# Graph attention on one core: the transposes leave the DMA queue; TensorE turns three heads, VectorE blocks and plain DMAs the fourth

## The chip, the cores and the metric

One core of a Trainium2 chip. The metric is the device time of one execution in microseconds; the kernel before was run three times, and one more execution was profiled.

## The reference

A graph attention layer with a layer norm ahead of it and a residual, 2048 nodes, 256 features, 4 heads of width 256, everything f32:

```python
h = jnp.maximum(_layernorm(x, axis=-1), 0.0)          # x: (2048, 256)
ht = (h @ W).reshape(N, 4, 256).transpose(1, 0, 2)    # W: (256, 1024)
src = jnp.einsum('hnd,hd->hn', ht, a_src)
dst = jnp.einsum('hnd,hd->hn', ht, a_dst)
e = jax.nn.leaky_relu(src[:, :, None] + dst[:, None, :], 0.01) + adj_mat[None]   # adj: (2048, 2048)
att = jax.nn.softmax(e, axis=-1)
h_prime = jnp.einsum('hij,hjd->hid', att, ht)
out = x + h_prime.mean(axis=0)
```

## The kernel before

**Start.** x, W and a are loaded; VectorE and ScalarE do the layer norm in four batches of 512 rows; TensorE turns h, and multiplies it by W for one block of 128 nodes after the other (`h_times_w`, L312, 12 matmuls of 512 columns each). Every product that wants f32 accuracy is made of f16 parts: a value is split into a scaled f16 "hi" and the f16 remainder "lo", and three products hi x hi, hi x lo, lo x hi are added. `hi_ht` (ScalarE, L431) and `lo_ht` (VectorE, L616) split the product into `ht`, through `tp`, two PSUM buffers of 128 x 1024 f32. `dst` goes through DRAM and comes back spread over all partitions as `dst_rows`; `src` becomes a column.

**Main stage.** 16 tiles t of 128 target nodes, and in each 4 heads h. For one (t, h):

1. `leaky` (ScalarE, L443): e = leaky(dst_rows + src), 128 x 2048 f32.
2. `scores` (VectorE, L644): adds the adjacency tile and finds the negated row maximum.
3. `exp` (ScalarE, L451): exponential, with the row sum.
4. The weights must be transposed, so that the 2048 source nodes lie on partitions in 16 chunks. Two ways exist. "By rows": `hi_rows` (ScalarE L467, for head 0 VectorE L658) and `lo_rows` (VectorE L664) split the rows into f16 parts in one of three slots of `rows16`, and `turn` (SyncE, L211) sends each part through a transposing DMA into `wt`. "By TensorE": `transpose_head` (L324) turns 16 blocks of 128 x 128 f32 into the two `tp` buffers, `hi_head` (ScalarE, L459) and `lo_head` (VectorE, L651) split each half into `wt`. Heads 0 to 2 always go by rows, head 3 by rows in every third tile and by TensorE in the eleven others.
5. `weighted_sum` (TensorE, L345): 16 chunks x 3 products = 48 matmuls of 256 columns into a PSUM bank of the head.
6. `output` (VectorE, L684): scales by the inverse row sum and adds to `x_out`; after the fourth head SyncE stores it.

**Order.** Each engine runs one queue in the order written by hand, and the engines meet only at semaphores. TensorE: `weighted_sum` of heads 0, 1, 2, 3 of each tile, with `transpose_head` behind head 0. SyncE's queue holds the transposing DMAs, the adjacency load two tiles ahead (L197), the store of tile t-2 (L205) and the load of x (L201). `e` has one buffer per head, `wt` one per head with its hi and lo part; the next tile's `hi` may write `wt` only when the sums that read it are done (`sums_done`). The sums of (t, h) wait until `output` (t-1, h) has emptied the bank (`acc_step`).

Of the kernel before, what the change touches and what calls it, by code (L numbers as in the profile page):

```python
# [5 lines left out]
ALU = mybir.AluOpType  # L6
# [22 lines left out]
def gat_layer(nc, x, adj, W, a, out):  # L29
# [6 lines left out]
    ROW_SLOTS = 3  # L36
# [5 lines left out]
    TURN_INC = 2 * 16  # L42
    assert HEADS == 4 and KC == 2 and D == F and N == 2048

    def by_rows(t, h):

        return h < HEADS - 1 or t % 3 == 2

    row_heads = [(t, h) for t in range(TILES) for h in range(HEADS) if by_rows(t, h)]

    def slot(t, h):
        return row_heads.index((t, h)) % ROW_SLOTS

    def turn_count(t, h):

        return row_heads.index((t, h)) // ROW_SLOTS + 1

    ctx = ExitStack()
    with ctx:
# [12 lines left out]
        rows16 = sb("rows16", [P, ROW_SLOTS, 2, N], F16)  # L72
# [22 lines left out]
        def two_heads(h):  # L95
# [9 lines left out]
        a_sb = rows16[:, 0].rearrange("p x n -> p (x n)").bitcast(F32).rearrange("p (h s d) -> p h s d", h=HEADS, s=2)  # L105
        hT16_places = [rows16[:, h].rearrange("p x n -> p (x n)").rearrange("p (b x k j) -> p b x k j", b=2, x=2, k=KC)
                       for h in (1, 2)]
        w_scale = scales[:, 0:1]
# [44 lines left out]
        hi_of_rows, lo_of_rows, turned = [  # L153
            [sem(f"{what}{u}") for u in range(ROW_SLOTS)] for what in ("hi_of_rows", "lo_of_rows", "turned")]
# [16 lines left out]
        def heads_before(t, h):  # L171

            return HEADS * t + h

        def weights(t, h):

            return wt[:, h]

        def group(t, half):

            return TILES + 2 * sum(not by_rows(s, HEADS - 1) for s in range(t)) + half

        def half_head(t, part, half):
            return weights(t, HEADS - 1)[:, part, HALF * half:HALF * (half + 1)].rearrange("p c i -> p (c i)")
# [9 lines left out]
        def _(sp):  # L194
# [68 lines left out]
        def _(pe):  # L263
# [54 lines left out]
            def transpose_half(t, half):  # L318
                g = group(t, half)
                pe.wait_ge(exp_done, HEADS * (t + 1))  # L320
                pe.wait_ge(lo_of_group, g - 1)
                for b in range(HALF):
                    c = HALF * half + b
                    last = pe.transpose(tp[:, g % 2, b * P:(b + 1) * P], e[:, HEADS - 1, c * P:(c + 1) * P],  # L324
                                        ident[:, :])
                last.then_inc(group_in_tp, 1)

            def transpose_head(t):
                transpose_half(t, 0)
                transpose_half(t, 1)  # L330

            def weighted_sum(t, h):
                if t == 0:
                    pe.wait_ge(src_ready, 1)
                else:
                    pe.wait_ge(acc_step, heads_before(t - 1, h) + 1)
                if by_rows(t, h):
                    pe.wait_ge(turned[slot(t, h)], TURN_INC * turn_count(t, h))
                for c in range(TILES):
                    if t == 0 and h == 0:  # L340
                        pe.wait_ge(lo_of_group, c + 1)
                    if not by_rows(t, h) and c % HALF == 0:
                        pe.wait_ge(lo_of_group, group(t, c // HALF) + 1)
                    for w_part, ht_part in ((0, 0), (0, 1), (1, 0)):
                        last = pe.matmul(f_ps[:, h, 0:D], weights(t, h)[:, w_part, c, :],  # L345
# [37 lines left out]
            weighted_sum(0, 0)  # L383
            weighted_sum(0, 1)
            transpose_head(0)
            weighted_sum(0, 2)
            weighted_sum(0, 3)
            for t in range(1, TILES):
                weighted_sum(t, 0)
                if not by_rows(t, HEADS - 1):  # L390
                    transpose_head(t)
                for h in range(1, HEADS):
                    weighted_sum(t, h)

        @block.scalar
        def _(act):
# [36 lines left out]
            def leaky(t, h):  # L433
# [20 lines left out]
            def hi_head(t):  # L454
                wait(act, sums_done, heads_before(t - 1, HEADS - 1) + 1)
                for half in range(2):
                    g = group(t, half)
                    act.wait_ge(group_in_tp, g + 1)
                    nc.scalar.activation(half_head(t, 0, half), tp[:, g % 2, :], ACT.Copy,  # L459
                                         scale=W_SCALE).then_inc(hi_of_group, 1)  # L460

            def hi_rows(t, h):
                act.wait_ge(exp_done, HEADS * t + h + 1)
                wait(act, turned[slot(t, h)], TURN_INC * (turn_count(t, h) - 1))
                if t == 0 and h == 2:
                    act.wait_ge(group_in_tp, TILES)
                nc.scalar.activation(rows16[:, slot(t, h), 0], e[:, h, :], ACT.Copy, scale=W_SCALE).then_inc(  # L467
                    hi_of_rows[slot(t, h)], 1)
# [38 lines left out]
            hi_rows(0, 0)  # L507
# [271 lines left out]
```

## Time and profile before

| | us |
|---|---|
| median of 3 runs | 445.27 |
| lowest, highest | 441.3, 447.7 |
| profiled execution | 442.51 |
| its span, first to last instruction | 440.7 |
| TensorE busy | 421.0 (96%) |
| VectorE busy | 380.7 (86%) |
| ScalarE busy | 378.8 (86%) |
| packets of the DMA queue of SyncE, share of 16 engines' span | 94.4% |

Busy time is the union of an engine's instructions. PE is TensorE's matmul side, PEld its weight loads, DVE is VectorE, ACT ScalarE, SPq SyncE's queue of DMA issues. The matmuls of a pipelined stream overlap in the records, so the mean length of one is longer than the pace of the stream. Each idle time is put down to what released the engine.

### The profile page before, as it was taken

What the parts mean: (1) busy time and instruction counts of PE and PEld (TensorE: products, weight loads), DVE (VectorE), ACT (ScalarE), POOL (GpSimd) and SP (SyncE); (2) the same over time, 40 slices, a digit from 0 to 9 for tenths busy, and PEclk for the clock granted to TensorE, in tenths of its full rate; (3) what the DMA queues carried; (4) which work ended last, traced back from release to release, by engine and by line L of the source; (5) the groups of instructions that cost most, each with busy time, mean ns of one, the idle gap of its engine ahead of it and who ended that gap; (6) DMA issues with size and microseconds to landing.
All of it is one profiled execution on the core that took longest, in us unless ns stands there. A gap on an engine that the chain in (4) does not pass through costs nothing.

```text
span 440.7 us, 8443 instructions
## 1 busy us (share of the span) xinstructions
PE 421.0 (96%) x3584; PEld 352.9 (80%) x3584; DVE 380.7 (86%) x431; ACT 378.8 (86%) x306; POOL 0.7 (0%) x6
## 2 busy tenths in 40 slices
PE   7889988799999999999999998999998899999997
PEld 6544435699888989888989887989887788988896
DVE  3997489899999999999989899998989979999820
ACT  5466799899999999999898999898999889899610
POOL 0000000000000000000000000000000000000000
PEclk9999999899999999999999999999999999999999
DMA  8600659999999999999999999999999999999950
GB/s 266 237 0 3 271 159 156 271 169 217 180 232 205 194 231 196 248 207 219 186 227 211 234 188 233 208 225 191 216 198 240 186 217 187 241 206 194 198 103 12
DMA packets 230742, 85.53 MB, mean 194 GB/s; under 512 B 221601, under 2 KB 227745, under 8 KB 228017
## 3 DMA queue, kind: packets, MB, share of 16 engines
q1 hardware_dynamic: 230560, 84.98, 94.4%
q8 instruction: 28, 0.46, 0.4%
q14 instruction: 10, 0.07, 0.0%
q10 hardware_dynamic: 144, 0.01, 0.0%
HBM read 27.27 MB, written 2.13 MB: 67 GB/s over the span
## 4 chain that ended last, share of the span: by engine, by line
PE 80%; DMA 7%; DVE 6%; ACT 5%; SPq 1%; issue 0%
PE f_ps L345 71%; DMA wt<-rows 5%; PE tp L324 4%; PE tp L312 4%; DMA wt<-in_x_dram 2%; ACT ht L431 2%; ACT e L451 1%; ACT e L443 1%; PE f_ps L288 1%; DVE ht L616 1%; DVE stats L561 1%; SPq L211 1%; ACT rows L467 1%; DVE e L600 1%; DVE e L644 1%; DVE adj_sb L592 1%
## 5 line engine op out<-in xcount | busy, mean ns | idle before, releaser
L345 PE MATMUL f_ps<-ht,wt 128*128 128x256 f16 x3072 | 340.1, 273 | 7.8 <-DMA wt<-rows 5.5
L345 PEld LDWEIGHTS f_ps<-ht,wt 128*128 128x128 f16 x3072 | 300.9, 98 | 45.2 <-issue 4.2
L644 DVE CUSTOM_DVE_ANT_0 e<-e,adj_sb 128x2048 f32<-128x2048 f32 x64 | 146.2, 2284 | 4.6 <-ACT e L443 1.9
L664 DVE SCALAR_TENSOR_TENSOR rows<-e,rows 128x2048 f16<-128x2048 f32 x53 | 121.4, 2291 | 16.4 <-ACT rows L467 15.6
L451 ACT ACTIVATE e<-e,neg_max 128x2048 f32<-128x2048 f32 x64 | 127.5, 1992 | 1.2 <-DVE neg_max L644 1.2
L443 ACT ACTIVATE e<-dst_rows,src_col 128x2048 f32<-128x2048 f32 x64 | 127.5, 1992 | 0.6 <-DMA dst_rows<-dst_dram 0.6
L467 ACT ACTIVATE rows<-e 128x2048 f16<-128x2048 f32 x38 | 72.6, 1912 | 2.7 <-DMA wt<-rows 1.4
L312 PE MATMUL tp<-adj_sb,rows 128*128 128x512 f16 x192 | 43.3, 379 | 6.1 <-DVE ht L616 5.2
L312 PEld LDWEIGHTS tp<-adj_sb,rows 128*128 128x128 f16 x192 | 17.9, 98 | 30.0 <-DVE ht L616 8.7
L684 DVE SCALAR_TENSOR_TENSOR x_out<-f_ps,row_inv,x_out 128x256 f32<-128x256 f32 x64 | 30.6, 478 | 12.1 <-PE f_ps L345 11.8
L459 ACT ACTIVATE wt<-tp 128x1024 f16<-128x1024 f32 x22 | 21.3, 1018 | 19.7 <-PE tp L324 19.7
L651 DVE SCALAR_TENSOR_TENSOR wt<-tp,wt 128x1024 f16<-128x1024 f32 x22 | 25.9, 1217 | 6.5 <-ACT wt L459 6.5
L431 ACT ACTIVATE ht<-tp 128x1024 f16<-128x1024 f32 x16 | 16.3, 1021 | 11.7 <-PE tp L312 11.5
L616 DVE SCALAR_TENSOR_TENSOR ht<-tp,ht 128x1024 f16<-128x1024 f32 x16 | 19.5, 1221 | 7.0 <-ACT ht L431 6.9
L324 PE MATMUL tp<-ident,e 128*128 128x128 f32 x176 | 21.0, 273 | 0.0
L324 PEld LDWEIGHTS tp<-ident,e 128*128 128x128 f32 x176 | 19.6, 140 | 0.1
L658 DVE TENSOR_SCALAR rows<-e 128x2048 f16<-128x2048 f32 x15 | 18.3, 1222 | 0.0
L451 ACT ACTIVATION_READ_ACCUMULATOR e<-e,neg_max 128x1 f32 x64 | 12.1, 190 | 0.0
L561 DVE BATCH_NORM_STATS2 stats<-wt 128x6 f32<-128x256 f32 x16 | 5.7, 414 | 6.7 <-DMA wt<-in_x_dram 6.7
L356 PE MATMUL tp<-ident 128*128 128x256 f16 x66 | 9.8, 320 | 1.5 <-POOL ident L259 1.5
L356 PEld LDWEIGHTS tp<-ident 128*128 128x128 f16 x66 | 7.5, 115 | 3.3 <-POOL ident L259 1.5
L405 ACT ACTIVATE wt<-wt,shift,rstd 128x256 f32<-128x256 f32 x16 | 8.3, 588 | 0.2 <-DVE shift L579 0.2
(52 smaller groups left out, 69.1 us busy)
## 6 DMA issues: line engine op xcount, KB each, us to landing
adj_sb<-in_adj_dram SPq DMA_DIRECT2D x16, 1024.0 KB, 6.4
dst_rows<-dst_dram SPq DMA_DIRECT2D x4, 1024.0 KB, 7.9
x_out<-in_x_dram SPq DMA_DIRECT2D x16, 128.0 KB, 3.0
out_dram<-x_out SPq DMA_DIRECT2D x16, 128.0 KB, 2.7
wt<-rows SPq DMA_TRANSPOSE x106, 4.9
wt<-in_x_dram SPq DMA_DIRECT2D x3, 512.0 KB, 8.6
e<-in_L_gnn_W_dram SPq DMA_DIRECT2D x2, 512.0 KB, 5.6
rows<-in_L_gnn_a_dram SPq DMA_DIRECT2D x1, 1024.0 KB, 11.4
```

Of the source, the lines that this page charges most:

```text
L312: last = pe.matmul(tp[:, t % 2, BANK * b:BANK * (b + 1)], hT16(batch, y)[:, k, at:at + P], w16[:, z, k, BANK * b:BANK * (b + 1)], start=(y ...
L324: last = pe.transpose(tp[:, g % 2, b * P:(b + 1) * P], e[:, HEADS - 1, c * P:(c + 1) * P], ident[:, :])
L345: last = pe.matmul(f_ps[:, h, 0:D], weights(t, h)[:, w_part, c, :], ht[:, ht_part, c, h * D:(h + 1) * D], start=(c == 0 and w_part == ht_p ...
L431: nc.scalar.activation(ht[:, 0, t, :], tp[:, t % 2, :], ACT.Copy, scale=HT_SCALE).then_inc(hi_of_group, 1)
L443: nc.scalar.activation(e[:, h, :], dst_rows[:, h, :], ACT.Prelu, bias=src_col[:, HEADS * t + h:HEADS * t + h + 1], alpha=SLOPE).then_inc(l ...
L451: nc.scalar.activation(e[:, h, :], e[:, h, :], ACT.Exp, bias=neg_max[:, h:h + 1], scale=-1.0, accum_out=row_sum[:, t % 2, h:h + 1]).then_i ...
L467: nc.scalar.activation(rows16[:, slot(t, h), 0], e[:, h, :], ACT.Copy, scale=W_SCALE).then_inc(hi_of_rows[slot(t, h)], 1)
L616: nc.vector.scalar_tensor_tensor(ht[:, 1, t, :], tp[:, t % 2, :], HT_SCALE, ht[:, 0, t, :], ALU.mult, ALU.subtract).then_inc(lo_of_group, 1)
L644: nc.vector.tensor_tensor_reduce(e[:, h, :], e[:, h, :], adj_sb[:, t % 2, :], -1.0, FLT_MAX, ALU.add, ALU.min, neg_max[:, h:h + 1]).then_i ...
L651: nc.vector.scalar_tensor_tensor(half_head(t, 1, half), tp[:, g % 2, :], W_SCALE, half_head(t, 0, half), ALU.mult, ALU.subtract).then_inc( ...
L664: nc.vector.scalar_tensor_tensor(rows16[:, u, 1], e[:, h, :], W_SCALE, rows16[:, u, 0], ALU.mult, ALU.subtract).then_inc(lo_of_rows[u], 1)
L684: nc.vector.scalar_tensor_tensor(x_out[:, u, :], f_ps[:, h, 0:D], row_inv[:, u, h:h + 1], x_out[:, u, :], ALU.mult, ALU.add).then_inc(acc_ ...
```

## The change

- No DMA transposes. `rows16` becomes `room`, of the same size; the slots and their counts go.
- Heads 0 to 2 of every tile: `transpose_head` on TensorE, `hi_head` on ScalarE, `lo_head` on VectorE, through the two `tp` buffers.
- Head 3 of every tile: VectorE transposes `e` in blocks of 32 x 32 (`transpose_blocks`, f32, one instruction of 128 x 2048). Sixteen plain DMAs (`move_blocks`), one for each pair of partition quadrants, carry the blocks to the partitions where a full transpose has them; each moves 32 rows of 16 pieces of 32 f32. Then `hi_turned` (ScalarE) and `lo_turned` (VectorE) split the 128 x 2048 result into `wt`.
- The order on TensorE is a list, `order`: (t,0), (t,1), (t-1,3), (t,2). The sums of head 3 come two heads after head 2 of their tile. The transposes of the next turned head go ahead of each `weighted_sum`, except at head 3.
- ScalarE's and VectorE's orders are written anew; at the start the `rows` steps between the `ht` copies go, and leaky (0,3), exp (0,2) and all that follows come behind the last `ht` copy.
- On SyncE the store is of tile t-1 and the x load of t+1, both behind the sixteen DMAs; the adjacency load t+2 stands ahead of them.

```diff
-    ROW_SLOTS = 3
+    PE_HEADS = 3
-    TURN_INC = 2 * 16
+    SIDE = 32
+    QUADS = P // SIDE
+    PIECES_INC = 16 * QUADS * QUADS
+    def pe_heads():
+        for t in range(TILES):
+            yield from (u for u in ((t, 0), (t, 1), (t - 1, 3), (t, 2)) if u[0] >= 0)
+        yield TILES - 1, 3
+    order = list(pe_heads())
+    def place(t, h):
+        return order.index((t, h))
...
+        blocks = room[:, 0].rearrange("p x n -> p (x n)").bitcast(F32)
+        turned32 = room[:, 1].rearrange("p x n -> p (x n)").bitcast(F32)
...
             def store(t):
-                sp.wait_ge(acc_step, HEADS * (t + 1))
+                sp.wait_ge(acc_step, place(t, HEADS - 1) + 1)
...
-            def turn(t, h):
-                wait(sp, sums_done, heads_before(t - 1, h) + 1)
-                for part, halves in enumerate((hi_of_rows, lo_of_rows)):
-                    sp.wait_ge(halves[slot(t, h)], turn_count(t, h))
-                    sp.dma_start_transpose(weights(t, h)[:, part], rows16[:, slot(t, h), part]).then_inc(
-                        turned[slot(t, h)], 16)
+            def move_blocks(t):
+                sp.wait_ge(blocks_ready, t + 1)
+                wait(sp, lo_of_turned, t)
+                for q in range(QUADS):
+                    for k in range(QUADS):
+                        sp.dma_start(
+                            turned32.rearrange("p (c i) -> p c i", i=P)[SIDE * k:SIDE * (k + 1), :, SIDE * q:SIDE * (q + 1)],
+                            blocks.rearrange("p (c k s) -> p k c s", k=QUADS, s=SIDE)[SIDE * q:SIDE * (q + 1), k]).then_inc(
+                                pieces_in, 16)
...
+            sp.wait_ge(group_in_tp, TILES)
+            load_adj(1)
             for t in range(TILES):
                 if t + 2 < TILES:
                     load_adj(t + 2)
+                move_blocks(t)
+                if t >= 1:
+                    store(t - 1)
+                    if t + 1 < TILES:
+                        load_x(t + 1)
...
+            def transpose_head(t, h):
+                pe.wait_ge(exp_done, HEADS * t + h + 1)
+                for half in range(2):
+                    g = group(t, h, half)
+                    pe.wait_ge(lo_of_group, g - 1)
+                    for b in range(HALF):
+                        c = HALF * half + b
+                        last = pe.transpose(tp[:, g % 2, b * P:(b + 1) * P], e[:, h, c * P:(c + 1) * P], ident[:, :])
+                    last.then_inc(group_in_tp, 1)
...
                 for c in range(TILES):
+                    if h >= PE_HEADS and c == 0:
+                        pe.wait_ge(lo_of_turned, t + 1)
+                    if h < PE_HEADS and c % HALF == 0:
+                        pe.wait_ge(lo_of_group, group(t, h, c // HALF) + 1)
...
+            turns = [u for u in order if u[1] < PE_HEADS]
+            transpose_head(0, 0)
+            for t, h in order:
+                if h < PE_HEADS and turns.index((t, h)) + 1 < len(turns):
+                    transpose_head(*turns[turns.index((t, h)) + 1])
+                weighted_sum(t, h)
...
+            def hi_turned(t):
+                if t > 0:
+                    act.wait_ge(sums_done, place(t - 1, HEADS - 1) + 1)
+                act.wait_ge(pieces_in, PIECES_INC * (t + 1))
+                nc.scalar.activation(wt[:, HEADS - 1, 0].rearrange("p c i -> p (c i)"), turned32, ACT.Copy,
+                                     scale=W_SCALE).then_inc(hi_of_turned, 1)
...
+            for t in range(13, TILES):
+                hi_ht(t)
+            for t in range(TILES):
+                hi_head(t, 0)
                 leaky(t, 3)
                 exp(t, 2)
+                hi_head(t, 1)
                 if t + 1 < TILES:
                     leaky(t + 1, 0)
                 exp(t, 3)
+                if t > 0:
+                    hi_turned(t - 1)
+                if t + 1 < TILES:
+                    leaky(t + 1, 1)
+                    exp(t + 1, 0)
+                hi_head(t, 2)
+                if t + 1 < TILES:
+                    leaky(t + 1, 2)
+                    exp(t + 1, 1)
+            hi_turned(TILES - 1)
...
+            def transpose_blocks(t):
+                dve.wait_ge(exp_done, HEADS * (t + 1))
+                wait(dve, pieces_in, PIECES_INC * t)
+                if t == 0:
+                    dve.wait_ge(group_in_tp, TILES)
+                nc.vector.transpose(blocks, e[:, HEADS - 1, :]).then_inc(blocks_ready, 1)
+            def lo_turned(t):
+                dve.wait_ge(hi_of_turned, t + 1)
+                nc.vector.scalar_tensor_tensor(wt[:, HEADS - 1, 1].rearrange("p c i -> p (c i)"), turned32, W_SCALE,
+                                               wt[:, HEADS - 1, 0].rearrange("p c i -> p (c i)"), ALU.mult,
+                                               ALU.subtract).then_inc(lo_of_turned, 1)
...
+            for t in range(TILES):
+                if t > 1:
+                    output(t - 2, 3)
+                lo_head(t, 0)
+                scores(t, 3)
+                if t > 0:
+                    output(t - 1, 2)
+                lo_head(t, 1)
+                if t + 1 < TILES:
+                    scores(t + 1, 0)
+                invert_sums(t)
+                transpose_blocks(t)
+                output(t, 0)
+                if t > 0:
+                    lo_turned(t - 1)
+                if t + 1 < TILES:
+                    scores(t + 1, 1)
+                output(t, 1)
+                lo_head(t, 2)
+                if t + 1 < TILES:
+                    scores(t + 1, 2)
+            output(TILES - 2, 3)
+            lo_turned(TILES - 1)
+            output(TILES - 1, 2)
+            output(TILES - 1, 3)
```

## Rows read from the trace of the kernel before

**Rows 1.** The page: busy us, share of the span, instructions of each engine

```profile
PE 421.0 (96%) x3584; PEld 352.9 (80%) x3584; DVE 380.7 (86%) x431; ACT 378.8 (86%) x306; POOL 0.7 (0%) x6
```

**Rows 2.** The chain of waits: shares, then pieces with start and length in us

```profile
PE 80%; DMA 7%; DVE 6%; ACT 5%; SPq 1%; issue 0%
...
80.08 7.41 PE f_ps L345 x51
87.49 1.75 PE tp L324 x16
...
106.70 42.04 PE f_ps L345 x384
...
438.03 0.48 DVE x_out L684
```

**Rows 3.** From 86 to 441 us: TensorE's waits (total, times, longest), and the window

```profile
PE f_ps L345 <- DMA wt<-rows: 5.5, 5, 1.7
...
86.00:441.00 355.00, 346.54 (x3166) 310.98 (x3164) 315.90 (x299) 314.99 (x235) 0.00 (x0) 1.00 1.04 201
```

**Rows 4.** Costliest groups: busy us, mean ns of one, idle time before them

```profile
L345 PEld LDWEIGHTS f_ps<-ht,wt 128*128 128x128 f16 x3072 | 300.9, 98 | 45.2 <-issue 4.2
L644 DVE CUSTOM_DVE_ANT_0 e<-e,adj_sb 128x2048 f32<-128x2048 f32 x64 | 146.2, 2284 | 4.6 <-ACT e L443 1.9
L664 DVE SCALAR_TENSOR_TENSOR rows<-e,rows 128x2048 f16<-128x2048 f32 x53 | 121.4, 2291 | 16.4 <-ACT rows L467 15.6
L451 ACT ACTIVATE e<-e,neg_max 128x2048 f32<-128x2048 f32 x64 | 127.5, 1992 | 1.2 <-DVE neg_max L644 1.2
L443 ACT ACTIVATE e<-dst_rows,src_col 128x2048 f32<-128x2048 f32 x64 | 127.5, 1992 | 0.6 <-DMA dst_rows<-dst_dram 0.6
L467 ACT ACTIVATE rows<-e 128x2048 f16<-128x2048 f32 x38 | 72.6, 1912 | 2.7 <-DMA wt<-rows 1.4
L684 DVE SCALAR_TENSOR_TENSOR x_out<-f_ps,row_inv,x_out 128x256 f32<-128x256 f32 x64 | 30.6, 478 | 12.1 <-PE f_ps L345 11.8
L459 ACT ACTIVATE wt<-tp 128x1024 f16<-128x1024 f32 x22 | 21.3, 1018 | 19.7 <-PE tp L324 19.7
L651 DVE SCALAR_TENSOR_TENSOR wt<-tp,wt 128x1024 f16<-128x1024 f32 x22 | 25.9, 1217 | 6.5 <-ACT wt L459 6.5
L658 DVE TENSOR_SCALAR rows<-e 128x2048 f16<-128x2048 f32 x15 | 18.3, 1222 | 0.0
```

**Rows 5.** DMA queue of SyncE from 200 to 206 us: packets, MB, share of 16 engines

```profile
q1 hardware_dynamic: 4900, 1.24, 122.5%
```

**Rows 6.** The other hardware queue, 0 to 30 us, and its one issue

```profile
q10 hardware_dynamic: 144, 0.01, 0.3%
...
a_part<-in_L_gnn_a_dram ACTq DMA_DIRECT2D x1, 8.0 KB, 2.1
```

**Rows 7.** Timeline of SyncE's issues: start, length in us

```profile
6.19 2.65 SPq L201 DMA_DIRECT2D x_out<-in_x_dram  x2
...
438.54 0.34 SPq L205 DMA_DIRECT2D out_dram<-x_out  x1
```

**Rows 8.** Timeline from 44 to 82 us: start and length in us

```profile
72.66 5.08 PE L345 MATMUL f_ps<-ht,wt 128*128 128x256 f16 x45
...
78.80 1.22 DVE L616 SCALAR_TENSOR_TENSOR ht<-tp,ht 128x1024 f16<-128x1024 f32 x1
```

**Rows 9.** Windows of 2 us: length, busy of each engine, PEclk, DMA share, GB/s

```profile
78.00:80.00 2.00, 0.00 (x0) 0.00 (x0) 2.00 (x2) 2.00 (x2) 0.00 (x0) 1.00 1.00 332
80.00:82.00 2.00, 1.92 (x14) 1.57 (x15) 0.36 (x2) 2.00 (x3) 0.00 (x0) 0.80 1.05 259
82.00:84.00 2.00, 2.00 (x11) 1.44 (x10) 2.00 (x3) 0.83 (x2) 0.00 (x0) 0.50 1.21 247
```

**Rows 10.** Windows of undisturbed sums at a lower and a higher DMA share

```profile
195.00:200.00 5.00, 5.00 (x49) 4.49 (x47) 4.97 (x5) 4.97 (x6) 0.00 (x0) 1.00 0.94 261
200.00:203.00 3.00, 3.00 (x30) 2.69 (x28) 3.00 (x4) 3.00 (x2) 0.00 (x0) 1.00 1.42 190
```

More of the change, by code:

```diff
@@ L152, in gat_layer @@
         lo_of_group = sem("lo_of_group")
-        hi_of_rows, lo_of_rows, turned = [
-            [sem(f"{what}{u}") for u in range(ROW_SLOTS)] for what in ("hi_of_rows", "lo_of_rows", "turned")]
+        blocks_ready = sem("blocks_ready")
+        pieces_in = sem("pieces_in")
+        hi_of_turned = sem("hi_of_turned")
+        lo_of_turned = sem("lo_of_turned")
         sums_done = sem("sums_done")
@@ L169, in wait, with group, half_head @@
                 eng.wait_ge(s, count)
[L171 to L184, printed above, removed]
+        def group(t, h, half):
+            return TILES + 2 * (PE_HEADS * t + h) + half
+        def half_head(t, h, part, half):
+            return wt[:, h, part, HALF * half:HALF * (half + 1)].rearrange("p c i -> p (c i)")
         def hT16(k, part):
@@ L335, in weighted_sum @@
                 else:
-                    pe.wait_ge(acc_step, heads_before(t - 1, h) + 1)
-                if by_rows(t, h):
-                    pe.wait_ge(turned[slot(t, h)], TURN_INC * turn_count(t, h))
+                    pe.wait_ge(acc_step, place(t - 1, h) + 1)
                 for c in range(TILES):
[L340 to L343, printed above, removed]
+                    if h >= PE_HEADS and c == 0:
+                        pe.wait_ge(lo_of_turned, t + 1)
+                    if h < PE_HEADS and c % HALF == 0:
+                        pe.wait_ge(lo_of_group, group(t, h, c // HALF) + 1)
                     for w_part, ht_part in ((0, 0), (0, 1), (1, 0)):
-                        last = pe.matmul(f_ps[:, h, 0:D], weights(t, h)[:, w_part, c, :],
+                        last = pe.matmul(f_ps[:, h, 0:D], wt[:, h, w_part, c, :],
                                          ht[:, ht_part, c, h * D:(h + 1) * D],
@@ L506, in _ @@
             hi_ht(10)
-            hi_rows(0, 0)
             hi_ht(11)
@@ L669, in invert_sums @@
                 dve.wait_ge(exp_done, HEADS * (t + 1))
-                wait(dve, acc_step, HEADS * (t - 1))
+                if t >= 2:
+                    dve.wait_ge(acc_step, place(t - 2, HEADS - 1) + 1)
                 nc.vector.tensor_scalar(row_inv[:, u, :], row_sum[:, u, :], w_scale, HEADS * SUM_SCALE,
@@ L677, in output @@
                 u = t % 2
-                dve.wait_ge(sums_done, heads_before(t, h) + 1)
+                dve.wait_ge(sums_done, place(t, h) + 1)
                 if h == 0:
@@ L716, in _ @@
             scores(0, 1)
[L717 to L720 removed]
+            for t in range(10, 13):
+                lo_ht(t)
             scores(0, 2)
[L722 to L737 removed]
+            for t in range(13, TILES):
+                lo_ht(t)
+            for t in range(TILES):
                 if t > 1:
                     output(t - 2, 3)
[L740 to L742 removed]
+                lo_head(t, 0)
                 scores(t, 3)
[L744 to L745 removed]
+                if t > 0:
+                    output(t - 1, 2)
+                lo_head(t, 1)
                 if t + 1 < TILES:
```

152 lines of the change are left out of this document (16 added, 136 removed).

## The prediction, made before the change was run

> **What bounds the kernel now.** I read the busy shares first: TensorE 96%, VectorE and ScalarE 86% [rows 1]. Shares of the whole span don't say which engine ends last, so the chain of waits is next [rows 2]: 80% of it is TensorE, and from 80 us to the end it is nearly nothing else. Its pieces give TensorE's prices: 384 matmuls of the sums in 42.04 us, so 109.5 ns each and 5.25 us for the 48 of one head; 16 transposes of head 3 in 1.75 us. (The lengths of single matmuls overlap, so only such a piece of the chain can be divided.) The waits behind 86 us confirm it: TensorE waited there for the transposing DMAs five times, 5.5 us in all [rows 3]; the granted clock over that stretch was 1.00 [rows 3]. So the present main stage is 64 x 5.25 = 336.0 us of sums, 11 x 1.75 = 19.3 us of transposes, and a few us of waiting.
>
> **The part that grows: TensorE.** Heads 0 to 2 of all 16 tiles are now turned by it, 48 heads in place of 11. The price is the one in the trace, the same instruction with the same tile shape: 37 x 1.75 = 64.8 us more, and no other TensorE work goes. Beside nothing: TensorE is in order and already full. What is removed, 106 DMA transposes, was worth at most those 5.5 us of waits.
>
> **ScalarE and VectorE per tile** [rows 4]. Back to back, an instruction overlaps the next by some hundredths, so I take 2 x 0.97 and 2 x 1.18 for the halves of 1.02 and 1.22. ScalarE then: 4 leaky 2.00, 4 exponentials 2.09 (0.1 for the read of the row sum), three heads' hi parts out of PSUM, 1.94 each, and one hi pass for head 3 of 1.91: 8.0 + 8.4 + 5.8 + 1.9 = 24.1 us. VectorE: 4 scores 2.37 (0.08 for the read of the maximum), six lo halves 1.18, one lo pass 2.29, 4 outputs 0.48, the inversion of the sums 0.4, and the square-block transpose, which no row shows. Bounds for it from the passes of the same 2048 columns: 1.22 us (f32 in, f16 out, the fast one) and 2.29 (a pass with two inputs); doubled, 4.6, as the worst end. It reads and writes 4 bytes, so I take 2.2, near the slow pass. Sum 9.5 + 7.1 + 2.3 + 1.9 + 0.4 + 2.2 = 23.4 us. TensorE: 4 x 5.25 + 3 x 1.75 = 26.25 us. So TensorE stays the longest by 2.1 us, and the question is whether the orders let it run unbroken.
>
> The Trainium skill bears on that unknown twice. "VectorE: DVE Perf Modes", section "The three transpose paths", gives 311 ns for a 128x128 bf16 tile; sixteen of those would be an estimate of 5.0 us. "Vector Engine (DVE) Microarchitecture Reference", section 3.8, says the transpose is pipelined at one element per cycle and lane, which would be an estimate of about 2.1 us. By the second the sum below stands; by the first it is the rival of the queues.
>
> **The orders laid side by side.** Let 0 be the start of the transposes (t,1) on TensorE. They end at 1.75, sums (t,0) at 7.0, transposes (t,2) at 8.75, sums (t,1) at 14.0, sums (t-1,3) at 19.25, transposes (t+1,0) at 21.0, sums (t,2) at 26.25. ScalarE in its order: hi (t,0) ends at -4.2, leaky (t,3) -2.2, exp (t,2) -0.1; it waits 1 us for the first half of transposes (t,1), hi (t,1) 2.85, leaky (t+1,0) 4.85, exp (t,3) 6.95, hi of the carried head (t-1,3) 8.9, leaky 10.9, exp (t+1,0) 13.0, hi (t,2) 15.0, leaky 17.0, exp (t+1,1) 19.1, then 1 us of waiting. VectorE: scores (t+1,0) 7.2, inversion 7.6, block transpose 9.8, output 10.3, lo of (t-1,3) 12.6, scores 15.0, output 15.5, lo (t,2) 17.9 (its first half 16.7), scores (t+1,2) 20.3. What each need leaves: sums (t-1,3) start at 14.0 and need 12.6, 1.4 us to spare; transposes (t+1,0) start at 19.25 and need that first half at 16.7, the second at 20.1 against 17.9; the transposes (t+1,1) need exp (t+1,1) at 19.1 against 26.25. So the period is TensorE's 26.25 us, with little room. The closed loop of exp (t,3), inversion, block transpose, lo, sums (t-1,3), first transposes, hi, leaky, exp, hi, leaky, exp takes about 23.7 us; it decides above a block transpose of 4.7 us, while 3.6 already moves the sums of head 3.
>
> **The plain DMAs.** Sixteen per tile, each 32 rows x 16 pieces of 128 bytes: 8192 pieces, 512 per DMA engine. The trace has no plain DMA of such pieces. Nearest rows: in a stretch with nothing but transposing DMAs, 4900 packets of about 254 bytes took 122.5% of 16 engines' 6 us, 24.0 ns each [rows 5]; the 144 small packets of the other queue took 0.3% of 16 x 30 us, 10 ns each [rows 6]. So 5 to 12 us of transfer, doubled at the worst end to 24.6 (a piece as two packets), and 2.1 us to land as the smallest DMA does [rows 6]. SyncE's share: a store of 128 KB cost it 0.34 us with idle queues, two loads of 128 KB 1.3 each behind full ones [rows 7], so 5.4 to 21 us for 16, beside the transfer. I take the dear packet: 12.3 + 2.0 = 14.3 us from the first issue to the last landing. The window for it: the DMAs start after lo (t-1,3), at 12.6, and hi of (t,3) comes up at 6.95 of the next tile, 33.2: 20.6 us, 22 with the room above. Hidden, at no cost, until the tail. If not hidden, the loop of DMAs, hi (1.9) and lo (2.3) sets a period of D + 4.4. On SyncE the load of the adjacency tile t+2 stands ahead of the sixteen and goes out at 0.2, a tile early; store and x load come behind them, at 21 to 33, and are needed at 36.
>
> The Trainium skill has a rule against this change: "DMA: Bandwidth & Descriptors", section "Specifications", says transfers under 512 bytes fall below line rate and are done as read-modify-write. What it would do here is the rival of the DMAs. Its section "Why small descriptors are slow (HBM only)" says that transfers within SBUF are spared, which goes with the row's 24 ns.
>
> **Start and end.** Today sums (0,0) start at 72.7 and the last matmuls of h times W hand over at 80.0, because three hi passes of rows and a leaky stand between the ht copies [rows 8]. Without them the last lo_ht ends near 74.4; transposes (0,0) need it and end at 75.3, hi and lo at 77.5, transposes (0,1) 78.4. Sums (0,0) start at 78.4. In tile 0 ScalarE is behind: exp (1,0) ends at 90.5 and hi (0,2) comes after it, its lo at 93.9, so TensorE, free at 90.8, waits 3.3 us ahead of transposes (1,0). A wait of 2.34 us cost clock in the old trace: 0.80 and 0.50 in the two stretches behind it, the lower level 1.2 of 2.4 GHz, and 51 matmuls took 7.41 us in place of 5.57 [rows 2, 9]. Two such gaps here (before and in tile 0): 3.3 us more for the clock. Tile 1 is at the reference position to within 0.4 us.
> At the end sums (15,2) end at 24.5 of the last tile, but the last blocks' DMAs start only after lo (14,3), at about 10.4 there (fewer scores ahead of it); 14.3 + 1.9 + 2.3 brings lo (15,3) to 28.9. A wait of 4.4 us with nothing to cover it, and behind it the last 5.25 us of sums at a fallen clock, 3 us more (bounds 0 and 5.25, from the two levels). Then output, store and end: 2.7 us after the last matmul as now [rows 2].
>
> **Sum.** 78.4 + 336.0 + 46 x 1.75 = 80.5, together 494.9; waits and clock at the start 3.5 + 3.3; tail 4.4 + 3.0; end 2.7: 511.8 us of span. Around it the profiled execution has 442.51 - 440.7 = 1.8, so 513.6 against 442.51. The median of the three runs is 445.27, 2.8 higher, but their spread goes with the DMA waits that vanish here, so I add nothing: 513 us.
>
> **The rivals.**
> Queues. VectorE or ScalarE sets the period: a block transpose of 4.6 us, or hand-offs of 0.1 us that eat the 1.3 us of room. For it: ScalarE has 2.1 us a tile to spare, and one needed operand only 1.4. Against: the loops close at 23.7. Price: 1 to 2 us on each of 15 tiles, 528 to 543; I put it at 532.
> DMAs. A piece costs two packets, 48 ns, or issue takes 1.3 us each: D = 24 to 27, period 28.4 to 31.4, 15 x (2.15 to 5.15) = 32 to 77 more, and 10 to 13 at the tail: 555 to 602. Against: the largest price seen is 24 ns at twice the bytes. It decides from D = 22 us.
> The other side, not slower: the weighted sums are held at 109 ns each by the weight loads sharing SBUF with the transposing DMAs' writes, and go faster once those are gone. The point: 64.8 us of added transposes and the rest are made good only if the 3072 matmuls fall by 22 ns each, to 87. Loads have a mean of 98 ns [rows 4], and TensorE issued 10 instructions a us at a DMA share of 0.94 as at 1.42 [rows 10]. Even at 98 ns the time would be 478. For 445 there is hardly any room.
> A faster start and tail alone (transfer at 10 ns, gaps kept short, no clock lost) gives 501: that is the low end of my own case.
>
> **How the numbers follow.** My case (500 to 522) 0.68, queues 0.18, DMAs 0.12, not slower 0.02. Range 500 to 545: it takes in the queues and leaves the DMAs out. About 2% is what a measurement of this kernel can tell from no change. Faster 0.01, same 0.01, slower 0.98.
>
> **What would show it.** TensorE busy about 490 us; per tile 26.25 us in the windows; clock 1.00 behind 110 us; 16 transposes in 1.75 us; the block transpose at 2.2 us; pieces landing within 15 us of their first issue, and no ScalarE wait for them before the last tile; a gap of some 4 us ahead of the last head. ScalarE waiting for the pieces in every tile, a period over 27, or a matmul pace under 105 ns would prove me wrong.

## The result, and the profile after

| | before | after |
|---|---|---|
| median, us | 445.39 | 506.69 |
| lowest, highest | 441.3, 447.7 | 505.15, 507.25 |
| profiled execution | 442.51 | 507.20 |
| its span | 440.7 | 505.4 |

The ratio is 1.138, 95% interval 1.129 to 1.147. The forecast was 513, in a range of 500 to 545.

First the shares and the chain of the page after, then TensorE's line of the costliest groups and the others that answer to [rows 1, 2 and 4]:

```profile
PE 487.1 (96%) x4176; PEld 420.3 (83%) x4176; DVE 402.1 (80%) x469; ACT 405.3 (80%) x358; POOL 0.7 (0%) x6
...
q1 hardware_dynamic: 145248, 46.19, 36.3%
...
PE 81%; ACT 6%; DVE 5%; DMA 3%; SPq 2%; issue 2%; ACTq 0%
PE f_ps L332 61%; PE tp L318 16%; PE tp L305 3%; SPq L210 2%; DVE ht L585 2%; ACT e L425 2%; DMA e<-in_L_gnn_W_dram 1%; ACT e L433 1%; ACT ht L413 1%; PE f_ps L281 1%; DMA dst_rows<-dst_dram 1%; ACT wt L442 1%; DVE e L613 1%; DVE wt L634 1%; PE f_ps L272 1%
...
L318 PE MATMUL tp<-ident,e 128*128 128x128 f32 x768 | 93.8, 276 | 4.9 <-DVE wt L620 3.3
...
L449 ACT ACTIVATE wt<-room 128x2048 f16<-128x2048 f32 x16 | 30.5, 1907 | 12.5 <-DMA room<-room 12.5
L634 DVE SCALAR_TENSOR_TENSOR wt<-room,wt 128x2048 f16<-128x2048 f32 x16 | 36.5, 2279 | 4.6 <-ACT wt L449 4.6
L630 DVE STREAM_TRANSPOSE room<-e 128x2048 f32<-128x2048 f32 x16 | 36.8, 2299 | 0.0
```

TensorE is 96% busy as before, in a span 64.7 us longer: its busy time grew by 66.1 us. The packets of the DMA queue fell from 94.4% to 36.3% of the span, which bought no more than the 5.5 us of waits of [rows 3]. The block transpose, which no row of before showed, takes 2.30 us.

The main stage, window 110 to 463 us (length, busy time and count of TensorE, its weight loads, VectorE, ScalarE, GpSimd; clock, DMA share, GB/s), beside [rows 3], and three pieces of the chain:

```profile
110.00:463.00 353.00, 353.00 (x3236) 323.65 (x3235) 301.37 (x297) 309.19 (x257) 0.00 (x0) 1.00 0.38 87
```

```profile
110.68 10.48 PE f_ps L332 x96
122.91 5.24 PE f_ps L332 x48
...
136.88 10.48 PE f_ps L332 x96
```

TensorE has no wait in 353 us. 48 matmuls of the sums take 5.24 us, as before (42.04 us for 384), although the DMA share fell from 1.04 to 0.38: the rival by which the sums go faster without the transposing DMAs is out. The two heads without transposes between them, (t,1) and (t-1,3), recur after 26.20 us, which is 4 x 5.24 + 3 x 1.75.

The start and the end are where the rest lies. Timeline of the two long waits, start and length in us:

```profile
78.61 5.40 PE L332 MATMUL f_ps<-ht,wt 128*128 128x256 f16 x48
...
93.11 3.60 PE L318 MATMUL tp<-ident,e 128*128 128x128 f32 x16 [2.11 <-DVE wt L620]
```

```profile
477.31 15.88 PE L332 MATMUL f_ps<-ht,wt 128*128 128x256 f16 x144
478.96 10.70 SPq L210 DMA_DIRECT2D room<-room  x16
...
491.18 1.91 ACT L449 ACTIVATE wt<-room 128x2048 f16<-128x2048 f32 x1 [12.54 <-DMA room<-room]
493.12 2.29 DVE L634 SCALAR_TENSOR_TENSOR wt<-room,wt 128x2048 f16<-128x2048 f32 x1 [4.64 <-ACT wt L449]
...
495.56 7.07 PE L332 MATMUL f_ps<-ht,wt 128*128 128x256 f16 x48 [2.36 <-DVE wt L634]
```

Behind each of these two waits TensorE is slow: 16 transposes took 3.6 us in place of 1.75, the last 48 matmuls 7.07 in place of 5.24. The last pieces landed 491.18 - 478.96 = 12.2 us behind their first issue.

### The profile page after: what moved, and what is told of

Read it like the earlier page. It is cut to its first block, busy times and chain, and to the rows that moved or that the text cites. A ratio compares the mean times of both kernels' runs of the same rounds, so it can differ in the third digit from the quotient of the medians.

```text
span 505.4 us, 9873 instructions
## 1 busy us (share of the span) xinstructions
PE 487.1 (96%) x4176; PEld 420.3 (83%) x4176; DVE 402.1 (80%) x469; ACT 405.3 (80%) x358; POOL 0.7 (0%) x6
## 3 DMA queue, kind: packets, MB, share of 16 engines
q1 hardware_dynamic: 145248, 46.19, 36.3%
## 4 chain that ended last, share of the span: by engine, by line
PE 81%; ACT 6%; DVE 5%; DMA 3%; SPq 2%; issue 2%; ACTq 0%
PE f_ps L332 61%; PE tp L318 16%; PE tp L305 3%; SPq L210 2%; DVE ht L585 2%; ACT e L425 2%; DMA e<-in_L_gnn_W_dram 1%; ACT e L433 1%; ACT ht L413 1%; PE f_ps L281 1%; DMA dst_rows<-dst_dram 1%; ACT wt L442 1%; DVE e L613 1%; DVE wt L634 1%; PE f_ps L272 1%
## 5 line engine op out<-in xcount | busy, mean ns | idle before, releaser
L332 PE MATMUL f_ps<-ht,wt 128*128 128x256 f16 x3072 | 344.9, 273 | 2.4 <-DVE wt L634 2.4
L620 DVE SCALAR_TENSOR_TENSOR wt<-tp,wt 128x1024 f16<-128x1024 f32 x96 | 113.1, 1218 | 45.3 <-ACT wt L442 45.2
L442 ACT ACTIVATE wt<-tp 128x1024 f16<-128x1024 f32 x96 | 93.0, 1018 | 49.4 <-PE tp L318 49.4
L318 PE MATMUL tp<-ident,e 128*128 128x128 f32 x768 | 93.8, 276 | 4.9 <-DVE wt L620 3.3
L318 PEld LDWEIGHTS tp<-ident,e 128*128 128x128 f32 x768 | 86.8, 142 | 6.6 <-issue 2.7
L305 PE MATMUL tp<-adj_sb,room 128*128 128x512 f16 x192 | 43.0, 379 | 4.3 <-DVE ht L585 4.3
L305 PEld LDWEIGHTS tp<-adj_sb,room 128*128 128x128 f16 x192 | 18.1, 98 | 27.7 <-DVE ht L585 7.1
L656 DVE SCALAR_TENSOR_TENSOR x_out<-f_ps,row_inv,x_out 128x256 f32<-128x256 f32 x64 | 30.2, 471 | 13.2 <-PE f_ps L332 13.2
L449 ACT ACTIVATE wt<-room 128x2048 f16<-128x2048 f32 x16 | 30.5, 1907 | 12.5 <-DMA room<-room 12.5
L634 DVE SCALAR_TENSOR_TENSOR wt<-room,wt 128x2048 f16<-128x2048 f32 x16 | 36.5, 2279 | 4.6 <-ACT wt L449 4.6
L630 DVE STREAM_TRANSPOSE room<-e 128x2048 f32<-128x2048 f32 x16 | 36.8, 2299 | 0.0
```

Of the source, the lines that this page charges most:

```text
L305: last = pe.matmul(tp[:, t % 2, BANK * b:BANK * (b + 1)], hT16(batch, y)[:, k, at:at + P], w16[:, z, k, BANK * b:BANK * (b + 1)], start=(y ...
L318: last = pe.transpose(tp[:, g % 2, b * P:(b + 1) * P], e[:, h, c * P:(c + 1) * P], ident[:, :])
L332: last = pe.matmul(f_ps[:, h, 0:D], wt[:, h, w_part, c, :], ht[:, ht_part, c, h * D:(h + 1) * D], start=(c == 0 and w_part == ht_part == 0 ...
L442: nc.scalar.activation(half_head(t, h, 0, half), tp[:, g % 2, :], ACT.Copy, scale=W_SCALE).then_inc(hi_of_group, 1)
L449: nc.scalar.activation(wt[:, HEADS - 1, 0].rearrange("p c i -> p (c i)"), turned32, ACT.Copy, scale=W_SCALE).then_inc(hi_of_turned, 1)
L620: nc.vector.scalar_tensor_tensor(half_head(t, h, 1, half), tp[:, g % 2, :], W_SCALE, half_head(t, h, 0, half), ALU.mult, ALU.subtract).the ...
```

## Experiments

All are edits of the changed kernel or of the kernel before. Differences of the first eight are against the 506.69 us of the changed kernel, which were measured at another time: beside them the kernel before had medians of 443.5 to 444.2 us, beside the changed kernel 445.39. Sums (0,0) start anywhere from 77.5 to 80.1 us in these executions. So a difference of 1 to 2 us between two totals carries little weight; periods and waits within a trace carry the argument.

**Head 3 by TensorE too.** The list has four heads in plain order, PE_HEADS is 4, `hi_head` and `lo_head` of head 3 stand in the places of its old steps.

```diff
-    PE_HEADS = 3
+    PE_HEADS = 4
...
-            yield from (u for u in ((t, 0), (t, 1), (t - 1, 3), (t, 2)) if u[0] >= 0)
-        yield TILES - 1, 3
+            yield from ((t, h) for h in range(HEADS))
...
-                move_blocks(t)
...
```

> The changed kernel with head 3 turned by TensorE too, no block transpose and no plain DMAs of pieces. Theory (TensorE alone sets the pace, at 1.75 us for each head it turns): 16 more heads, +28.0 us, and the tail without its wait (2.4 us) and its slow clock (1.8 us): 506.7 + 28.0 - 4.2 = 530.5 us, period 28.0. Rival (the chain of head 3, block transpose, DMAs, hi, lo, holds the tile at 26.2): its removal gives back what it held, under 515 us.

Measured: 526.99 us (526.11 to 528.59). 16 x 1.75 = 28.0 more, the tail 4.2 less; the remaining 3.5 us is the wait at the start with its slow clock (2.11 + 1.85), which I had left out of the sum and which is gone too. TensorE again has no wait (90 to 510 us). So the plain DMAs and the block transpose spare TensorE 28 us in this arrangement, and hold nothing back. The rival is out.

**Half of the transposes.**

```diff
-                    for b in range(HALF):
+                    for b in range(HALF if t == 0 else HALF // 2):
```

> The changed kernel with 8 of the 16 transposes of each TensorE-turned head left out behind tile 0 (the other columns of tp keep the values of tile 0, so the output is not the reference's). Theory: TensorE falls from 26.2 to 23.6 us a tile, and ScalarE with 24.1 us of work is next: 15 x 2.1 = 31 us less, some 3 given back at the tail where the last DMAs now have less cover: about 478 us, ScalarE over 97% busy in the middle windows. If nothing else came next: 506.7 - 39.4 = 467 us. Rival (queues hold the tile): over 495 us.

Measured: 471.55 us (470.43 to 472.46), 35.1 less. The hi step of the carried head (head 3, whose sums come two heads late), once per tile, gives the period:

```profile
274.42 1.91 ACT L449 ACTIVATE wt<-room 128x2048 f16<-128x2048 f32 x1
...
298.00 1.91 ACT L449 ACTIVATE wt<-room 128x2048 f16<-128x2048 f32 x1
```

23.58 us, exactly TensorE's 4 x 5.24 + 3 x 0.87. TensorE still had no wait; ScalarE did not take over at 24.1. Its sum was too high: instructions back to back start 1.9 us apart, not 2.0. Of the 15 x 2.62 = 39.3 us the tail gave back 2.5: its wait grew from 2.4 to 4.9 us, since TensorE reaches the end earlier than the DMAs do. Another 1.5 us in the profiled execution is a later start of sums (0,0), 80.1 us, where the edit changes nothing yet.

**A quarter of the transposes.** The same line with HALF // 4.

> The changed kernel with 4 of the 16 transposes of each TensorE-turned head behind tile 0 (the other columns of tp keep tile 0's values, so the output is not the reference's). TensorE would be at 4 x 5.24 + 3 x 0.44 = 22.3 us a tile. Theory, from the run with half of the transposes, where TensorE still set 23.58: the next bound is ScalarE with 23.0 us (instructions back to back start 1.9 us apart, not 2.0), so the period is 23.0 and the time 471.6 - 15 x 0.55 = 463 us. Rival A (nothing next): 452 + 1 = 453 us at 22.3. Rival B (the loop through the sums of head 3 sets more than 23.6): 472 us or above.

Measured: 460.81 us (460.42 to 461.4), period 22.85. A window of it, and of the kernel's waits:

```profile
300.00:323.00 23.00, 22.58 (x208) 20.16 (x206) 22.32 (x23) 23.00 (x20) 0.00 (x0) 1.00 0.45 104
```

```profile
PE f_ps L332 <- DVE wt L634: 5.1, 12, 0.4
```

Here ScalarE is busy without a gap, 23.00 of 23.00, and TensorE waits 0.4 us in each tile. That is the next bound: 22.85 us a tile. The changed kernel runs 3.35 us a tile above it, so in it the price of a turned head is TensorE's alone.

**The block transpose twice, in the chain.**

```diff
+                nc.vector.transpose(spare, e[:, HEADS - 1, :]).then_inc(spare_done, 1)
+                dve.wait_ge(spare_done, t + 1)
                 nc.vector.transpose(blocks, e[:, HEADS - 1, :]).then_inc(blocks_ready, 1)
...
```

> The changed kernel with the block transpose done once more, into a spare buffer, ahead of the real one: 2.3 us more of VectorE in the chain of head 3 of every tile. Theory of the closed loop (exp, block transpose, lo, sums, transposes, hi and on to exp: 23.7 + 2.3 = 26.0, VectorE's own sum 25.8): the period stays at 26.25, only the start shifts by about 1 us and the tail by 2.3: about 510 us. Rival (the room ahead of the sums of head 3, 1.5 us, is all there is, and the rest is lost in every tile): 15 x 0.9 = 13 us more and the tail: 522 us or more.

Measured: 527.3 us (526.6 to 527.56). The rival was right and my closed loop wrong. The timeline of a tile, then the hi step a tile later:

```profile
274.31 1.91 ACT L451 ACTIVATE wt<-room 128x2048 f16<-128x2048 f32 x1
...
275.04 2.30 DVE L632 STREAM_TRANSPOSE room<-e 128x2048 f32<-128x2048 f32 x1
...
277.37 2.31 DVE L634 STREAM_TRANSPOSE room<-e 128x2048 f32<-128x2048 f32 x1
...
279.97 2.28 DVE L638 SCALAR_TENSOR_TENSOR wt<-room,wt 128x2048 f16<-128x2048 f32 x1
...
282.39 5.40 PE L334 MATMUL f_ps<-ht,wt 128*128 128x256 f16 x48 [0.78 <-DVE wt L638]
...
294.62 1.91 PE L320 MATMUL tp<-ident,e 128*128 128x128 f32 x16
295.75 1.94 ACT L444 ACTIVATE wt<-tp 128x1024 f16<-128x1024 f32 x2 [1.18 <-PE tp L320]
```

```profile
301.45 1.91 ACT L451 ACTIVATE wt<-room 128x2048 f16<-128x2048 f32 x1
```

The ring that closes goes on TensorE through the sums of head 3, transposes (t+1,0), sums (t,2) and only then the transposes (t+1,1) that ScalarE's next hi step waits for: 282.3 to 294.6, 12.3 us; 1.1 to its hi; 5.7 for hi, leaky and exp; 0.7 to the block transposes; 4.6 + 0.4 for them and the output, 2.3 for lo: 27.1 us, and the trace's period is 301.45 - 274.31 = 27.14. With one block transpose, 2.33 us less from its start to the next, the same ring is 24.8, 1.4 under TensorE's 26.2. My ring had left TensorE after the first transposes. Between the profiled executions the span grew by 19.3 us: 14 tiles x 0.94 = 13.2, 2.8 up to the first hi step (111.45 for 108.62; the wait in tile 0 is 4.45 for 2.11), 2.9 at the tail (a wait of 5.29 for 2.36) and 0.3 behind it. The medians lie 20.6 apart.

**The same work elsewhere.**

```diff
+            dve.wait_ge(group_in_tp, TILES)
...
+                wait(dve, spare_done, t)
+                nc.vector.transpose(spare, dst_rows[:, 0, :]).then_inc(spare_done, 1)
                 lo_head(t, 1)
```

> The changed kernel with a second block transpose in each tile (2.3 us, of dst_rows into a spare buffer), this time behind output (t-1,2) and ahead of lo (t,1), where VectorE waits 1.5 us anyway; 0.8 us of it reach the chain of head 3, which has 1.5 us of room. The same work as in the run with two block transposes in the chain (527.3 us). If the place in the chain is what cost there: 507 us, period 26.2. If VectorE's total is what cost: 527 us.

Measured: 508.09 us (507.2 to 509.95), period 26.20, by the hi step:

```profile
293.01 1.91 ACT L451 ACTIVATE wt<-room 128x2048 f16<-128x2048 f32 x1
...
319.21 1.91 ACT L451 ACTIVATE wt<-room 128x2048 f16<-128x2048 f32 x1
```

One block transpose more costs 20.6 us in the chain of head 3, and beside it 1.4 us, which is no more than two totals differ without a reason. The place decides, not VectorE's total.

**Head 3 carried one head less.** The output moves with the sums.

```diff
-            yield from (u for u in ((t, 0), (t, 1), (t - 1, 3), (t, 2)) if u[0] >= 0)
+            yield from (u for u in ((t, 0), (t - 1, 3), (t, 1), (t, 2)) if u[0] >= 0)
...
```

> The changed kernel with the sums of head 3 one head earlier on TensorE: order (t,0), (t-1,3), (t,1), (t,2), the output moved with them. TensorE's work is the same. Theory of the closed loop: the sums wait for lo of head 3, and behind them stand transposes, sums and transposes again before ScalarE gets on: 0.45 + 2.3 + 0.45 + 2.3 + 5.25 + 1.75 + 5.25 + 0.9 + 12 = 30.7 us a tile, 15 x 4.5 = 67 more: about 573 us. Rival 1 (each tile loses the whole wait of 5.6 us that the old schedule would show): 590 us. Rival 2 (two heads of delay are not needed): 507 us.

Measured: 642.9 us at a mean granted clock of 0.941, and 667.0, 669.3 and 670.1 at 0.885 to 0.890 (median 668.1), so no ratio is given. All three numbers were too low, even against the fastest. From the profiled execution at 670, whose period holds the price of its low clock too:

```profile
303.58 7.31 PE L332 MATMUL f_ps<-ht,wt 128*128 128x256 f16 x48 [5.43 <-DVE wt L634]
...
312.47 5.40 PE L332 MATMUL f_ps<-ht,wt 128*128 128x256 f16 x48
...
318.31 2.34 DVE L620 SCALAR_TENSOR_TENSOR wt<-tp,wt 128x1024 f16<-128x1024 f32 x2
...
319.68 2.61 PE L318 MATMUL tp<-ident,e 128*128 128x128 f32 x16 [1.80 <-DVE wt L620]
...
322.08 6.63 PE L332 MATMUL f_ps<-ht,wt 128*128 128x256 f16 x48
...
341.13 4.14 PE L332 MATMUL f_ps<-ht,wt 128*128 128x256 f16 x19 [5.43 <-DVE wt L634]
```

A tile takes 341.13 - 303.58 = 37.55 us against my 30.7. Two turns were missing again: VectorE's lo (t,2) stands behind the output of sums (t,1), 1.8 us in which TensorE waits, and then TensorE goes through sums (t,2) before the transposes that feed ScalarE. And behind these waits the clock was low (0.50 in 303 to 307 us, 0.65 in 320 to 324): the sums behind them show 7.31 and 6.63 us where the row of an undisturbed head shows 5.40, 3.1 us in each tile. So the two heads of delay are needed: one less costs 136 us in the fastest run.

**32 DMAs of half the pieces.**

```diff
-                        sp.dma_start(
-                            turned32...[SIDE * k:SIDE * (k + 1), :, SIDE * q:SIDE * (q + 1)], ...
+                        for c in (slice(0, HALF), slice(HALF, TILES)):
+                            sp.dma_start(
+                                turned32...[SIDE * k:SIDE * (k + 1), c, SIDE * q:SIDE * (q + 1)], ...
```

> The changed kernel with each of the sixteen DMAs of pieces cut in two (32 per tile, 256 pieces of 128 bytes each). In the changed kernel one issue takes SyncE 0.67 us and the last piece lands 12.2 us behind the first issue. If an issue has a fixed price: 32 x 0.67 + 1.5 = 22.9 us, more than the window of 20.6 us, period 27.3, the tail 10.7 us later: about 535 us. If an issue is paid by its pieces (1.3 ns each): 0.33 us each, 12.2 us as before, 507 us.

Measured: 570.11 us (568.65 to 571.61), 35 more than the higher of the two expectations. The price is of the issue, not of the pieces: 22.72 us for 32 issues, 0.71 each, where 16 took 10.7, 0.67 each. Both kinds have 32 rows, so whether rows count is not shown.

```profile
316.18 1.91 ACT L450 ACTIVATE wt<-room 128x2048 f16<-128x2048 f32 x1 [3.74 <-DMA room<-room]
316.19 2.31 DVE L631 STREAM_TRANSPOSE room<-e 128x2048 f32<-128x2048 f32 x1 [3.04 <-DMA room<-room]
...
321.74 22.72 SPq L211 DMA_DIRECT2D room<-room  x32
321.82 7.07 PE L333 MATMUL f_ps<-ht,wt 128*128 128x256 f16 x48 [2.19 <-DVE wt L635]
```

Once the DMAs set the period, the next block transpose stands in the loop, since it may not overwrite pieces on their way: 22.7 + 1.4 to land + 2.3 + 0.9 (output, with a late load of x) + 2.3 for lo = 29.6 us, and the hi steps of this run lie 28.4 to 29.9 apart. The formula D + 4.4 of the prediction (D is the time from the first issue to the last landing, 24.1 us here) had left it out, and so had this expectation: the loop is D + 5.5, and the decision point is D = 21 us, not 22. 14 x 3.4 = 48 us, the rest at the tail and the start.

**The gaps filled.** In an unused part of head 3's bank:

```diff
+                if (t, h) in ((0, 2), (TILES - 1, HEADS - 1)):
+                    if t > 0:
+                        pe.wait_ge(acc_step, place(t - 1, h) + 1)
+                    stay_busy(20, idle_late)
...
```

> The changed kernel with 20 matmuls that nobody reads, into unused columns of head 3's bank, in each of TensorE's two long waits (ahead of transposes (1,0), 2.1 us, and ahead of the last sums, 2.4 us). If what follows these waits is slow only because TensorE stood still: the transposes (1,0) fall from 3.6 to 1.75 us and the last sums from 7.08 to 5.24: 3.7 us less, 503.0 us, granted clock 1.00 behind both. If the slowness has another cause: 506.7 us, or a little more by the filling.

Measured: 504.37 us (503.89 to 505.66), 2.3 less by the medians and 1.6 by the spans of the profiled executions (503.8 for 505.4). A window behind the first wait and two around the end, of the changed kernel, and the end of this one:

```profile
94.00:98.00 4.00, 4.00 (x27) 3.79 (x27) 3.73 (x5) 3.67 (x5) 0.00 (x0) 0.68 0.58 98
...
494.00:498.00 4.00, 2.44 (x13) 1.78 (x14) 1.81 (x2) 0.00 (x0) 0.00 (x0) 0.74 0.00 0
498.00:502.00 4.00, 4.00 (x32) 3.33 (x31) 0.00 (x0) 0.00 (x0) 0.00 (x0) 0.84 0.00 0
```

```profile
492.00:496.00 4.00, 2.94 (x28) 2.42 (x27) 2.69 (x2) 1.19 (x1) 0.00 (x0) 1.00 0.00 0
496.00:500.00 4.00, 4.00 (x39) 3.60 (x37) 0.00 (x0) 0.00 (x0) 0.00 (x0) 1.00 0.00 0
```

The clock stays at 1.00, and by the timeline what follows is no longer slow:

```profile
93.79 2.14 PE L319 MATMUL tp<-ident,e 128*128 128x128 f32 x16
...
495.66 5.40 PE L333 MATMUL f_ps<-ht,wt 128*128 128x256 f16 x48 [1.06 <-DVE wt L639]
```

So the slowness behind these waits is the clock. The gain is smaller than the 3.7 us expected. From sums (0,0) to transposes (1,1) it is 1.5 us, as the filling, 2.3 us, is longer than the wait it covers. At the end the last sums are 1.7 us shorter, but the sixteen issues ahead of them took 11.57 us for 10.70, so 0.8 is left; and sums (0,0) started 0.7 us later in this execution.

Not every wait of this length lowers the clock. In the run with 32 DMAs TensorE waited as long at the same place, the clock stayed at 1.00 from 90 to 98 us, and the transposes were nearly at full pace:

```profile
92.02 2.14 PE L319 MATMUL tp<-ident,e 128*128 128x128 f32 x16 [2.10 <-DVE wt L621]
```

The runs of the changed kernel itself differ so: the fastest, 505.15 us, had a mean clock of 0.997, the two slowest, 507.2, had 0.990. What decides, no run shows.

**The kernel before, head 3 always or less often by TensorE.**

```diff
-        return h < HEADS - 1 or t % 3 == 2
+        return h < HEADS - 1
```

> The kernel before with head 3 turned by TensorE in all 16 tiles, in place of 11. If TensorE is the bound there: + 5 x 1.75 = 8.75 us, less the waits for transposing DMAs that vanish (5.5 us in all), 445 + 3 to 9 = 448 to 454 us. If the DMA queue is the bound: faster, under 443 us.

Measured: 444.84 us (443.47 to 446.15), ratio 1.003, interval 1.001 to 1.006, less than forecast. TensorE is unbroken, the DMA share is 0.94, against [rows 3]:

```profile
86.00:441.00 355.00, 355.00 (x3255) 321.09 (x3253) 317.38 (x303) 316.46 (x240) 0.00 (x0) 1.00 0.94 187
```

```diff
-        return h < HEADS - 1 or t % 3 == 2
+        return h < HEADS - 1 or t % 3 != 0
```

> The kernel before with head 3 turned by TensorE in 6 tiles and through transposing DMAs in 10, in place of 11 and 5. TensorE has 8.75 us less work. If it were the only bound: 435 us. Theory: the transposing DMAs, 8 of them in such a tile at 24 ns x 2090 packets / 16 = 3.1 us each beside the loads, need some 28 us there against 22 with 6; ten more of them give 31 us to the queue, which was full: 460 to 475 us.

Measured: 465.38 us (464.04 to 466.44), ratio 1.048. TensorE's waits there:

```profile
PE f_ps L345 <- DMA wt<-rows: 25.6, 15, 3.6
...
86.00:460.00 374.00, 347.75 (x3082) 304.95 (x3081) 315.79 (x293) 315.19 (x230) 0.00 (x0) 0.97 1.07 205
```

The waits grew by 20.1 us and the work fell by 8.75, which leaves 11 of the 21.5 us. The rest goes with the clock: 0.97 over these 374 us, against 1.00 in [rows 3], is some 10 us by estimate.

The kernel before thus stands where two bounds meet. Five heads more on TensorE cost 8.75 us of work and save the 5.5 us of waits; five more heads on the transposing DMAs cost 22 us. So the first five heads taken off that queue are nearly free; the 32 others that the change moved to TensorE had no wait left to save.

**The kernel before, its gap filled**, alone and together with head 3 always by TensorE:

```diff
+                    if t == 0 and h == 0 and c == TILES - 1:
+                        stay_busy(18, idle_late)
...
```

> The kernel before with 18 matmuls that nobody reads in TensorE's wait of 2.3 us for the last lo_ht, ahead of the last chunk of sums (0,0). There 51 matmuls behind the wait took 7.41 us in place of 5.57 at a granted clock down to 0.50. If the clock is all of it: 1.8 us less, 0.4%: 441.7 us. If the DMA queue or ScalarE takes over behind it: no difference.

> Both edits of the kernel before together: head 3 by TensorE in all tiles (444.8 us alone, TensorE without a single wait behind 86 us), and the wait in sums (0,0) filled (no difference alone, where the waits for transposing DMAs remained). If TensorE's clock gain of 1.8 us was eaten there by the DMA waits, it comes through here: 443.0 us, within 0.2% of the kernel before. If filling doesn't gain at all: 444.8 us.

Measured: 444.68 us, ratio 1.002 (0.998 to 1.005); together 443.92 us, ratio 1.001 (0.998 to 1.004). In the first, the 51 matmuls fell from 7.41 us to 5.74, but the kernel ended no earlier and waits for transposing DMAs of 4.6 us remained. The second lies between the two expectations, 0.9 us under head 3 by TensorE alone, within the spread. Whether the gain of the clock was eaten by DMA waits stays open, and no version here beats the kernel before.

## Why the prediction was right, and which steps were not

- **TensorE grows by 64.8 us and sets the pace.** Right, and shown by taking transposes away and adding them: a period of 23.58 us with half of them, again without a wait, and 28 us more of unbroken work with head 3 added. The span grew by 64.7 us, but that these numbers agree is partly chance: 5.5 us of waits went, and start and tail cost about as much.
- **ScalarE at 24.1 us a tile.** 1.25 too high; the bound met at a quarter of the transposes is 22.85. It changed nothing in the sum, but made the reserve look smaller.
- **The block transpose at 2.2 us.** 2.30. The page "Vector Engine (DVE) Microarchitecture Reference" of the Trainium skill, section 3.8, has one element per cycle and lane, by which the estimate was 2.1; the trace is near it. The 5.0 us worked out from "The three transpose paths" of "VectorE: DVE Perf Modes" doesn't hold here.
- **The closed loop of 23.7 us, deciding above a block transpose of 4.7.** This step failed. At two transposes of 2.3 the period was already 27.14. The ring through TensorE's sums (t,2) was missed, whose room is 1.4 us, the same as that ahead of the sums of head 3, and each tenth above it is lost in every tile. So it decides above a block transpose of 3.7 us, the point from which the prediction saw only the sums of head 3 move. The forecast of the time held in spite of it because the block transpose stayed at 2.30; the rival of the queues needed only 1.4 us more in that chain.
- **The DMAs hidden.** Right, with D at 12.2 instead of 14.3 us, against a limit of 21 instead of 22, for another reason than I gave: not the pieces but SyncE's issues, 0.67 us each. The pieces took half of what I took, as this row of the DMA view from 272 to 282 us in the changed kernel shows: 54.6% of 160 us over 7392 packets is 11.8 ns.

```profile
q1 hardware_dynamic: 7392, 0.92, 54.6%
```

- **Sub-512-byte transfers.** "DMA: Bandwidth & Descriptors" of the Trainium skill, section "Specifications", speaks against such pieces; at 11.8 ns they took half the time of a transposing packet of twice the bytes [rows 5, 24.0 ns]. Its section "Why small descriptors are slow (HBM only)" spares transfers within SBUF; no run here settles whether that holds, as SyncE's issues and not the DMA engines set the time of these DMAs. Read-modify-write itself no run here shows or excludes.
- **Start.** Sums (0,0) at 78.5, forecast 78.4. The wait in tile 0 and the clock took 4.0 us where I had 6.8: from 78.5 to the transposes at 101.7 lie 23.2 us, and the work in it is 19.2. The wait was 2.1 us for 3.3, and the clock fell behind it only, 1.85 us; behind the gaps ahead of sums (0,0) it did not fall, and they took 5.24. The prediction had 3.3 us for two such falls (by its own rows, 7.41 less 5.57 twice, 3.7).
- **Tail.** 2.4 us of waiting and 1.8 of clock in place of 4.4 and 3.0. The 2.0 us of the wait go with D, which is 2.1 us shorter. The terms of start and tail, 2.8 and 3.2 us too high, are the miss of 6.4 us in the span (511.8 against 505.4) but for 0.4, of which the matmul pace is the largest part.

## What to carry to other kernels

Work is moved from a full queue to a full engine only up to the point where the waits are gone: price every instruction of it on the receiving engine, and stop where that engine is unbroken. Close each ring of in-order queues through every instruction that stands between, on every engine, before calling a delay hidden; the smallest room between a need and its supply was here the room of a ring, and then an excess is paid in every tile. A DMA that was cut in two cost its issue twice.

## What the runs showed of the hardware

- The 16 DMAs with 512 pieces of 128 bytes took SyncE 0.67 us each, 32 with 256 pieces 0.71 each; stores of 128 KB took 0.62 and loads of 128 KB 0.33 in the main stage of the changed kernel.
- A piece of 128 bytes within SBUF took a DMA engine 11.8 ns, at a share of 54.6%.
- In the main stage the transposes of 128 x 128 f32 ran at 109 ns each at a granted clock of 1.00, with nothing but sums between them. Behind a wait of 2.11 us the clock was 0.68 in a window of 4 us, and 16 transposes took about twice their time, as at 1.2 GHz, the lower level; with matmuls that nobody reads in the wait it stayed at 1.00. Behind a wait of 2.10 us in another run it stayed at 1.00 without them.
- The block transpose took 2.30 us for 128 x 2048 f32, as long as a pass with two inputs (2.28).
